# The second layer of a decoder: its recurrence and its quantised layers rewritten, with the two samples in turns

**Profile.** The page is one execution under the profiler, slowest core; times in us unless marked ns, Lnnn a source line. Parts: engine busy times, 40 slices in busy tenths (PEclk is TensorE's granted clock), DMA queues, the critical chain, the costliest instruction groups (busy, mean ns, idle before and its releaser), DMA issues. The chain is left out here.

```text
span 482.7 us, 6584 instructions; the slowest of 8 cores (475.9 to 482.7 us)
## 1 busy us (share of the span) xinstructions
PE 377.9 (78%) x2372; PEld 230.7 (48%) x2372; DVE 267.5 (55%) x565; ACT 174.5 (36%) x472; POOL 116.1 (24%) x188
## 2 busy tenths in 40 slices
PE   7989999995999999999949999982597970014564
PEld 6767777662354444444416576651593730012231
DVE  0145253324685756676521577548446439996854
ACT  1423232320575656556404545311218203002430
POOL 1102111111253333253301423315500014611001
PEclk9999999998899999999995999887598875555757
DMA  7996000001999000000008937106600000000001
GB/s 191 264 314 204 0 1 0 0 2 15 291 343 328 7 1 1 0 1 1 1 0 233 313 117 203 29 25 184 213 1 1 1 0 0 1 0 1 0 0 43
DMA packets 9462, 40.20 MB, mean 83 GB/s; under 512 B 1988, under 2 KB 3160, under 8 KB 6872
## 3 DMA queue, kind: packets, MB, share of 16 engines
q1 hardware_dynamic: 8600, 39.63, 27.5%
q10 hardware_dynamic: 832, 0.17, 0.2%
HBM read 39.26 MB, written 0.53 MB: 82 GB/s over the span
## 5 line engine op out<-in xcount | busy, mean ns | idle before, releaser
L817 POOL TENSOR_SCALAR px<-px,xinv 128x512 f32<-128x512 f32 x64 | 43.2, 696 | 76.3 <-DVE xinv L738 76.3
L733 DVE TENSOR_REDUCE xmax<-xs 128x1 f32<-128x512 f32 x64 | 41.0, 683 | 26.9 <-PE xs L625 26.9
L683 ACT ACTIVATE px<-xs,xmax 128x512 f32<-128x512 f32 x64 | 43.7, 687 | 32.1 <-DVE xmax L733 32.1
L633 PEld LDWEIGHTS xt<-identf,px 128*128 128x128 f32 x256 | 28.5, 141 | 21.4 <-issue 19.4
L633 PE MATMUL xt<-identf,px 128*128 128x128 f32 x256 | 34.2, 275 | 3.8 <-ACT pT L677 3.4
L625 PE MATMUL xs<-kx,qx 64*128 64x512 f32 x128 | 31.8, 615 | 0.7 <-ACT qx L693 0.7
L648 PE MATMUL xo<-pT,vx 128*64 128x512 f32 x128 | 30.8, 604 | 0.9 <-DVE x L763 0.9
L300 PE MATMUL y<-wo,oaT 128*128 128x512 f32 x64 | 29.0, 596 | 0.8 <-DVE oaT L474 0.8
L493 POOL TENSOR_SCALAR pa<-pa,ainv 128x128 f32<-128x128 f32 x32 | 11.4, 376 | 74.8 <-DVE ainv L470 74.8
L397 ACT ACTIVATE pa<-pa,amax 128x128 f32<-128x128 f32 x32 | 12.4, 390 | 45.9 <-DVE amax L466 45.9
L89 POOL TENSOR_SCALAR rstd<-moments 128x1 f32<-128x1 f32 x10 | 3.1, 313 | 104.7 <-DVE moments L1690 104.7
(11 more groups left out here) (316 smaller groups left out, 825.5 us busy)
## 6 DMA issues: line engine op xcount, KB each, us to landing
d<-dram_d_in SPq DMA_DIRECT2D x2, 4096.0 KB, 30.2
w_rows<-dram_w_in SPq DMA_DIRECT2D x8, 1024.0 KB, 6.8
wo<-dram_wo_in SPq DMA_DIRECT2D x1, 3072.0 KB, 29.6
wo<-dram_wo_in SPq DMA_DIRECT2D x2, 1024.0 KB, 15.9
rows<-dram_rows_in SPq DMA_DIRECT2D x1, 1280.0 KB, 26.6
early_square<-dram_agg_in SPq DMA_DIRECT2D x1, 1024.0 KB, 7.6
gate<-dram_gate_in SPq DMA_DIRECT2D x1, 1024.0 KB, 22.6
early_square<-dram_bc_in SPq DMA_DIRECT2D x1, 1024.0 KB, 12.0
```

Of the source, the lines that this page charges most:

```text
L633: mm = pe.transpose(xt[e].t[:, m * 128:(m + 1) * 128], px[:, t % 4, e, m * 128:(m + 1) * 128], ident[:])
L683: act.activation(px[:, t % 4, e, :], bank.t[:], ACT.Exp, bias=xmax[:, t % 4, e:e + 1], accum_out=xsum[:, t % 4, e:e + 1]).then_inc(bank.dr ...
L733: dve.tensor_reduce(xmax[:, t % 4, e:e + 1], bank.t[:], X, ALU.max, negate=True).then_inc(x_max[e], 1)
L817: pool.tensor_scalar(tile, tile, xinv[:, t % 4, e:e + 1], 1.0, ALU.mult, ALU.mult).then_inc(x_norm[e], 1)
```

**Old kernel.**

| what | value |
|---|---|
| median of three runs | 486.34 us (486.06 to 503.12) |
| profiled execution, its own time | 484.69 us |
| its span on the slowest core | 482.7 us (cores: 475.9 to 482.7) |
| busy over the span: PE, DVE, ACT, POOL | 378, 268, 175, 116 us |
| from the first scan of the recurrence to the end | 397.65 to 480.3 us |

**Computes.**

```python
def step(carry, kv_t):                      # the recurrence; kt, vt: one token's k (x) and v (ctx)
    p, q, o = carry                         # begins with 0, 0, -1e38
    no = jnp.maximum(o, u + kt)
    A = jnp.exp(o - no)
    E = jnp.exp(u + kt - no)
    y = (A * p + E * vt) / (A * q + E)
    no2 = jnp.maximum(w + o, kt)
    A2 = jnp.exp(w + o - no2)
    E2 = jnp.exp(kt - no2)
    return ((A2 * p + E2 * vt, A2 * q + E2, no2), y)
...
def activation_quant(x):
    scale = 127.0 / jnp.clip(jnp.max(jnp.abs(x), axis=-1, keepdims=True), 1e-05, None)
    return jnp.clip(jnp.round(x * scale), -128, 127) / scale
def bitlinear(x, w):
    return jnp.einsum('bsd,hd->bsh', activation_quant(x), w_q) * scale
...
x = _layernorm(x + recurrence(x, ctx))
x = _layernorm(x + bitlinear(new_gelu(bitlinear(x, w1)), w2))       # 512 -> 2048 -> 512
```

**Patch.** The tiles of the recurrence get a column ahead of each chunk's 128 tokens that holds the empty state (`T1 = T + 1`). The factors `A` and `E` are made from one difference `d = u + k - o`, as exp(-relu(d)) and exp(-relu(-d)) on ScalarE, which also adds `u` and `w` as biases, chunk by chunk. TensorE transposes and sums numerator and denominator in PSUM, and VectorE divides after that. GpSimd has no part in the recurrence any more. The parts from `states` on have a hand-written order, in which sample 0 runs ahead. Scaling and rounding the four 512-wide tiles of the hidden layer moves to ScalarE. The product with `w2q` begins when the first transposed tile has been copied.

```diff
 PARTS = ("gate mix mixed_norm norm3 queries keys1 scores weights values turned heads output norm4 keys running exponents "
-         "differences states quotient recurrent norm5 up largest down norm6").split()
+         "differences states quotient norm5 up biggest quantise down norm6").split()
 ORDER = [(part, b) for part in PARTS[:PARTS.index("queries")] for b in range(B)]
 ORDER += [("queries", 0), ("keys1", 0), ("queries", 1), ("scores", 0), ("keys1", 1), ("scores", 1), ("weights", 0), ("weights", 1)]
-ORDER += [(part, b) for part in PARTS[PARTS.index("values"):] for b in range(B)]
+ORDER += [(part, b) for part in PARTS[PARTS.index("values"):PARTS.index("states")] for b in range(B)]
+ORDER += [("states", 0), ("quotient", 0), ("states", 1), ("norm5", 0), ("quotient", 1)]
+ORDER += [("up", 0), ("norm5", 1), ("biggest", 0), ("up", 1), ("quantise", 0), ("biggest", 1), ("down", 0), ("quantise", 1),
+          ("norm6", 0), ("down", 1), ("norm6", 1)]
...
-        wreset = sb("wreset", [128, NC, T])
-        reset = sb("reset", [128, NC, T])
+        magic = sb("magic", [128, 1])
+        decay = sb("decay", [128, NC, T1])
-        kk_ = each_sb("kk", [128, D])
+        kk_ = each_sb("kk", [128, NC, T1])
-        vv = each_sb("vv", [128, D])
-        on, pn, qn = (each_sb(n, [128, D + 1]) for n in ("on", "pn", "qn"))
-        p_h = each_sb("p_h", [128, 4 * D])
+        vv, on, pn, qn = (each_sb(n, [128, NC, T1]) for n in ("vv", "on", "pn", "qn"))
+        p_h = each_sb("p_h", [128, 2 * D + 2 * NC * T1])
...
+        def flat(tile):
+            return tile[:].rearrange("p c t -> p (c t)")
+        def current(tile):
+            return tile[:, :, 1:T1]
+        def previous(tile):
+            return tile[:, :, 0:T]
+        def kept_and_new(b):
+            return [p_h[b][:, 2 * D + n * NC * T1:2 * D + (n + 1) * NC * T1].rearrange("p (c t) -> p c t", c=NC) for n in range(2)]
+        def past_and_now(b):
+            return [of_hidden(p_h[b], n) for n in range(2)]
+        def of_chunk(ap, c):
+            return ap[:, c * T:(c + 1) * T]
...
                 yield "keys"
                 pe.wait_ge(done.sem, done.at(0, "x4"))
                 turn(k0, "kT", base[b][:])
-                yield "quotient"
-                pe.wait_ge(done.sem, done.at(0, "y"))
-                turn(k1, "wkv", kT_no[b][:])
+                yield "states"
+                def turned_sum(bank, use, parts):
+                    pe.wait_ge(bank.drained, bank.empty(0, use))
+                    for n, (sem, value, tile) in enumerate(parts):
+                        pe.wait_ge(sem, value)
+                        for m in range(NC):
+                            cols = slice(m * 128, (m + 1) * 128)
+                            mm = pe.matmul(bank.t[:, cols], tile[:, cols], ident[:], start=(n + m == 0), stop=(n == 1),
+                                           skip_group_check=True)
+                    mm.then_inc(bank.filled, 1)
+                turned_sum(k2, "den", ((scalar_did.sem, scalar_did.at(0, "now"), past_and_now(b)[1]),
+                                       (done.sem, done.at(0, "aq"), kT_no[b])))
+                turned_sum(k1, "num", ((done.sem, done.at(0, "ev"), x3T_uk[b]), (done.sem, done.at(0, "ap"), qT_before[b])))
                 yield "norm5"
                 pe.wait_ge(done.sem, done.at(0, "bound"))
                 turn(k2, "xq", xq[b][:])
...
-                yield "largest"
+                yield "quantise"
                 for n in range(4):
                     pe.wait_ge(done.sem, done.at(0, f"hq{n}"))
                     turn(bank[n], f"t{n}", hq(b, n))
                 yield "down"
                 for n in range(4):
                     pe.wait_ge(bank[n].drained, bank[n].read(0, f"t{n}"))
-                by_token(k0, "y", lambda c: hqT(b, c // 4)[:, c % 4 * 128:(c % 4 + 1) * 128], lambda c: W["w2q"][:, c, :], NH)
+                    for c in range(4 * n, 4 * n + 4):
+                        mm = pe.matmul(k0.t[:], hqT(b, n)[:, c % 4 * 128:(c % 4 + 1) * 128], W["w2q"][:, c, :],
+                                       start=(c == 0), stop=(c == NH - 1))
+                mm.then_inc(k0.filled, 1)
             take_turns(sample)
...
                 act.activation(tg[:, b, :], tg[:, b, :], ACT.Tanh, scale=0.5).then_inc(*mine.did("tanh"))
                 yield "mixed_norm"
-                drain(k2, "vT", vv[b][:])
+                act.wait_ge(k2.filled, k2.full(0, "vT"))
+                act.activation(current(vv[b]), chunks(k2.t[:]), ACT.Copy).then_inc(k2.drained, 1)
                 yield "norm3"
                 drain(k3, "x3T", x3T_uk[b][:])
                 yield "weights"
...
-                drain(k0, "kT", kk_[b][:])
+                act.wait_ge(k0.filled, k0.full(0, "kT"))
+                if b == 0:
+                    act.wait_ge(set_up, 1)
+                act.activation(current(kk_[b]), chunks(k0.t[:]), ACT.Copy).then_inc(*mine.did("kk"))
+                yield "running"
+                for c in range(NC):
+                    op = act.activation(of_chunk(x3T_uk[b][:], c), of_chunk(k0.t[:], c), ACT.Identity, bias=wu[:, c:c + 1])
+                op.then_inc(k0.drained, 1)
                 yield "exponents"
-                act.wait_ge(done.sem, done.at(0, "a2"))
-                act.activation(p_h[b][:, 2 * D:4 * D], p_h[b][:, 2 * D:4 * D], ACT.Exp).then_inc(*mine.did("expn"))
+                kept, new = kept_and_new(b)
+                act.wait_ge(done.sem, done.at(0, "zero"))
+                act.wait_ge(done.sem, done.at(0, "s"))
+                for c in range(NC):
+                    op = act.activation(kept[:, c, 1:T1], of_chunk(qT_before[b][:], c), ACT.Exp, bias=ww[:, c:c + 1])
+                op.then_inc(*mine.did("a2"))
+                act.wait_ge(done.sem, done.at(0, "e2"))
+                act.activation(current(new), chunks(heads[b][:]), ACT.Exp).then_inc(*mine.did("e2"))
                 yield "differences"
-                act.wait_ge(done.sem, done.at(0, "e"))
-                act.activation(p_h[b][:, 0:2 * D], p_h[b][:, 0:2 * D], ACT.Exp).then_inc(*mine.did("expo"))
+                past, now = past_and_now(b)
+                act.wait_ge(done.sem, done.at(0, "d"))
+                act.activation(past, kT_no[b][:], ACT.Relu)
+                act.activation(now, kT_no[b][:], ACT.Relu, scale=-1.0).then_inc(*mine.did("relu"))
+                act.wait_ge(mine.sem, mine.at(0, "relu"))
+                act.activation(p_h[b][:, 0:2 * D], p_h[b][:, 0:2 * D], ACT.Exp, scale=-1.0).then_inc(*mine.did("now"))
                 yield "norm5"
                 drain(k2, "xq", xqT[b][:])
                 yield "up"
                 for n in range(4):
                     act.wait_ge(bank[n].drained, bank[n].read(0, f"h{n}"))
                     act.activation(of_hidden(p_h[b], n), of_hidden(p_h[b], n), ACT.Gelu_apprx_tanh).then_inc(*mine.did(f"g{n}"))
-                yield "largest"
+                yield "quantise"
+                act.wait_ge(done.sem, done.at(0, "hm127"))
+                if b == 0:
+                    act.wait_ge(set_up, 1)
+                for n in range(4):
+                    tile = of_hidden(p_h[b], n)
+                    act.activation(tile, tile, ACT.Identity, bias=magic[:], scale=sc[b][:, 6:7]).then_inc(*mine.did(f"hr{n}"))
                 for n in range(4):
                     drain(bank[n], f"t{n}", hqT(b, n))
...
-            cst = Steps(ctx, nc, "constants_gpsimd", "power reset z r resets")
+            cst = Steps(ctx, nc, "constants_gpsimd", "power")
+            pool.memset(magic[:], MAGIC)
-            def decay_table():
-                pool.tensor_tensor(wreset[:], reset[:], per_feature(ww), ALU.add).then_inc(*cst.did("resets"))
-                pool.wait_ge(cst.sem, cst.at(0, "resets"))
+            def tables():
+                for b in range(B):
+                    pool.memset(vv[b][:, :, 0:1], 0.0)
+                    pool.memset(kk_[b][:, :, 0:1], NEVER)
+                pool.memset(decay[:, :, 0:1], NEVER)
+                pool.tensor_copy(current(decay), per_feature(ww)).then_inc(set_up, 1)
...
                 deviation("4", 1e-5)
-                yield "keys"
-                pool.wait_ge(k0.drained, k0.read(0, "kT"))
-                pool.tensor_tensor(chunks(x3T_uk[b][:]), chunks(kk_[b][:]), per_feature(wu), ALU.add).then_inc(*mine.did("uk"))
-                yield "running"
-
-                pool.wait_ge(done.sem, done.at(0, "on"))
-                pool.tensor_tensor(qT_before[b][:], on[b][:, 0:D], reset[:].rearrange("p c t -> p (c t)"), ALU.add)\
-                    .then_inc(*mine.did("before"))
-                yield "states"
-                pool.wait_ge(scalar[b].sem, scalar[b].at(0, "expo"))
-                pool.tensor_tensor(x3T_uk[b][:], of_hidden(p_h[b], 1), vv[b][:], ALU.mult).then_inc(*mine.did("ev"))
                 yield "quotient"
-                pool.wait_ge(done.sem, done.at(0, "q"))
```

(132 more changed lines are left out.)

**Effect.** The edit saved 3.3% of the run time.

The changed kernel took 470.0 and 470.1 us where the kernel before took 486.1 and 486.3 us: a ratio of 0.967 (95% interval 0.963 to 0.971). Stage times are medians over the cores of one profiled execution, each taken by itself, so two of them can miss their sum by 0.1 us.

The account below looks back on a forecast made before the run. VectorE was taken to bound the kernel where the change acts. The last product was to end 7 us (low clock) to 10 us (rising clock) earlier, taken as 8.5 us: 486.3 - 8.5 = 477.8 us, range 471.5 to 483.

Parts of the forecast that it names:

- within 2%: Whole kernel: the new time lies within 2% of the time before, chance 0.57; faster by over 2% had 0.40.
- VectorE bounds the recurrence, and its operations are stretched there: Recurrence: VectorE busy 32.6 of 34 us; scans take 2.22 us while GpSimd writes, 1.23 without; sums 1.68 against 0.68.
- 9 us off both samples: Recurrence: VectorE needs about 13.3 us per sample against some 17.8 us before, 9 us less over both.
- Fewer operations of VectorE: Recurrence: VectorE keeps thirteen 128x512 operations per sample where it had fifteen.
- ScalarE's longer chain: Recurrence: eight more 128x128 pieces and two Relus per sample; first sample's exponentials come some 2.8 us after VectorE wants them.
- The layers behind the recurrence: Quantised layers: with sample 0 ahead, its first w1 product overlaps the second sample's quotient; last product ends 7 to 10 us earlier.
- The second sample's rounding stands behind the first one's last product: Quantised layers: in the queues, the second sample's rounding comes after the first sample's last product; no size given.
- TensorE's clock: Products: last one ends some 7 us earlier if all run at the low clock, 10 us if it rises inside each.
- The way to the other side: Products and queues: gaps keep TensorE's clock low, ScalarE's chain and in-order queues hold both samples back; 487 us, no gain.

**Why the prediction was right on the cause and short on the size.**

The kernel became 16 us faster, 486.3 to 470.1 us; 8.5 us were forecast, 477.8 us, with "within 2%" as the likelier outcome, and 470.1 us lie below the lower end of its range, 471.5 us. The main cause of the measured gain is that GpSimd no longer works beside VectorE in the recurrence. The kernel before, with GpSimd's operations cut to 4 columns and all others kept, needed 28.7 us from the first scan to the second sample's statistics instead of 37.3 us. The new recurrence in the old order needed 28.3 us.

- **VectorE bounds the recurrence, and its operations are stretched there: right.** From the first scan to the second sample's statistics VectorE was busy for 36.85 of 37.34 us (the forecast's 32.6 of 34 us are those of a window that begins 10 us later and takes in the norms behind the recurrence). Five of its six scans took 2.0 to 2.2 us and four of its sums 1.6 to 1.75 us; without GpSimd all scans took 1.2 us and the sums 0.68 us. The nine long ones are 8.6 us above their short times, and with GpSimd's operations cut to 4 columns the stretch became 8.7 us shorter.
- **"9 us off both samples", from 35.6 to twice 13.3 us: the difference came out partly by luck.** The 35.6 us end with the first sample's sum (433.30 us in the trace); to the second one's statistics it is 37.3 us. The other side was too low as well, 26.6 us counted and 28.3 us measured with the old order of the parts, of which 1.59 us are a wait for ScalarE that was priced separately.
- **Fewer operations of VectorE: their gain is spent on waits.** Thirteen instead of fifteen per sample should be worth some 2.4 us (an estimate, four times 0.6). The new recurrence in the old order has VectorE busy for 26.0 of 28.6 us, the old one with GpSimd nearly idle for 28.1 of 28.7 us (one core of each): 2.1 us less work and 2.0 us more waiting, 1.59 us of it for ScalarE's exponentials.
- **ScalarE's longer chain gives back 2.8 us: too much.** It was 1.59 us, on the first sample only. ScalarE's 128x128 pieces had been counted at 0.39 us each, the time of one; back to back four took 1.28 us. So the forecast left 9 less 2.8, 6.2 us, for the recurrence, and 9.0 us were measured with this wait in them.
- **The layers behind the recurrence: this is the step that failed.** The prediction let the last product end 7 us earlier if all products ran at the low clock and 10 us if the clock rose inside each. It ended 15.4 us earlier, counted from the first scan (62.9 us behind it instead of 78.3 us, on the slowest cores). With 6.2 us for the recurrence, the forecast of 8.5 us has some 2.3 us for turns, rounding and the early start of the last product; they brought some 6.8 us. With the old order of the parts put back the time from the first scan to the end grew from 66.6 to 71.5 us: the turns are worth 4.9 us. With the rounding back on VectorE it grew to 69.4 us, 2.8 us; in that run the last product also took 5.78 us instead of 3.62 us, and the one ahead of it 3.62 us instead of 5.30 us.
- **"The second sample's rounding stands behind the first one's last product": true only of half of it.** ScalarE scaled those tiles at 451.3 to 454.2 us, beside that product (448.3 to 453.6 us). Only VectorE's four conversions, 1.42 us, came behind it.
- **TensorE's clock: no wide product ran wholly at the low clock, and yet the clock is not what the turns gave.** On the slowest core the four took 3.63, 5.60, 5.30 and 3.62 us, at a granted clock of 1.00, 0.64, 0.68 and 1.00; TensorE had run the transposing sums, other transposes or another product ahead of them. On four other cores the first took 5.0 to 5.4 us, and these needed 66.2 us from the first scan to the end, against 66.9 to 67.1 us on the rest. All four together, 18.2 us, are only 1.1 us shorter than the 19.2 us of before, and on core 1 they took 19.2 us, where with the old order put back they took 16.8 us. So the turns made the products longer. What they shortened is the products' part on the chain of waits: 16.4 us with the old order, 13.4 us in the changed kernel (core 1 of each); on the slowest cores it fell from 18.8 us before to 14.3 us. How the rest of the 4.9 us divides among VectorE's and ScalarE's work was not isolated by a run.
- **The way to the other side (gaps between the interleaved products, a low clock in all and queues that hold both samples back, 487 us) did not come, but one like it exists.** The turns put on the old kernel gave a ratio of 1.008 (1.000 to 1.016) and 85.8 instead of 82.4 us from the first scan on, because there the second sample's transposition stands in TensorE's queue ahead of the first sample's product. The changed kernel escapes it since it transposes ahead of the division. The products were longer there too, 22.0 us for the four on one core; what each of the two costs was not isolated. So the 4.9 us belong to turns and new recurrence together.

The sum of the gain, from the first scan to the end, in the order in which the parts were put in: 9.5 us for the recurrence (82.4 to 73.0), 1.5 us for the rounding and the early start of the last product (to 71.5), 4.9 us for the turns (to 66.6). The old recurrence with GpSimd nearly idle stands at 72.5 us.

**What to carry to other kernels.**

When VectorE bounds a stage in which GpSimd works too, compare the durations of one and the same VectorE operation with and without GpSimd beside it. The difference is the price of the help: here ten operations of GpSimd held VectorE up by about 9 us, where ten sums of its own would take some 6 us (an estimate, ten times 0.6). Before two samples are put in turns, list for each engine's queue what will stand ahead of the work that is to be hidden; the same order of parts gained 4.9 us with one recurrence and lost 3.4 us with the other.

**What the runs showed of the hardware.**

Beside a GpSimd sum of two SBUF tiles, a VectorE operation with two SBUF inputs takes longer, and by the times of the trace it waits and does not run more slowly. With idle GpSimd sums beside the new recurrence, a scan that takes 1.23 us alone began at 411.90 us in the trace and ended at 414.08 us, 1.09 us after GpSimd's operation had ended at 412.99 us; the next GpSimd operation, from 412.95 us, then took 2.18 us and ended 1.05 us after the scan, where the first of that run, which began just ahead of a scan, took 1.26 us. This agrees with the Trainium skill, "SBUF — State Buffer", section "Who interferes with whom": it calls the port pair that the two engines share an exclusive lock, and says that a VectorE instruction with two SBUF inputs contends with a GpSimd instruction that reads SBUF.

A `tensor_scalar` with one SBUF input waited as well. In the kernel before with its two samples in turns it took 1.35 us beside GpSimd and 0.49 us alone (timeline, core 2):

```profile
430.93 1.26 POOL L1669 TENSOR_TENSOR kk<-kk,p_h 128x512 f32<-128x512 f32 x1
...
431.12 1.35 DVE L1824 TENSOR_SCALAR heads<-residual,quant_scales 128x512 f32<-128x512 f32 x1
```

A reciprocal with one input did not. In the kernel before it took 3.34 us beside a GpSimd sum that ran until 424.54 us, and 3.34 us with GpSimd idle (timeline, core 6):

```profile
422.95 1.59 POOL L1666 TENSOR_TENSOR kk<-kk,p_h 128x512 f32<-128x512 f32 x1
423.35 3.34 DVE L1806 RECIPROCAL kk<-kk 128x512 f32<-128x512 f32 x1
...
428.65 3.34 DVE L1806 RECIPROCAL kk<-kk 128x512 f32<-128x512 f32 x1
```

By the same section of that page `tensor_scalar` can run in a mode that takes the second port, and an instruction with one input outside such a mode does not contend; the traces agree.
